# 16-head attention: outputs transposed and normalised in query layout, three shared groups of score passes per unit, q, k and v through VectorE's banks

## The diff under test

The order within a unit becomes: `open` of the first half beside two `mx`; `pv`; the second half's mask product; `st` of the first half beside `open` of the second; the fills that VectorE empties; `st` of the second half beside two `mx`; the fills that ScalarE empties. `sum` and `rb`, GpSimd's spreading and adding go. `tr` turns a group's unnormalised outputs and sums to query layout, VectorE inverts and multiplies there into AN, and once a batch `tb` turns AN back into AT for `out`. The projections v (both layers) and k and q (layer 3) are emptied by VectorE in place of ScalarE; v's bias is added there. Cut from the diff are removed constants and semaphores, the layout of `wo` (now its plain rows) and the ring counters that follow from the rest.

```diff
@@ -1007,16 +1005,15 @@
     if rope:
         places = {-18: [("xn", b)], -17: [("cT", b)], -16: [("xT", b)],
                   -15: [("k", b, 0)], -14: [("kp", b, 0)], -13: [("q", b, 0)], -12: [("qp", b, 0)],
-                  -9: [("k", b, 1)], -8: [("kp", b, 1), ("KQ", b, 0)], -7: [("q", b, 1)], -6: [("qp", b, 1)],
+                  -9: [("k", b, 1)], -8: [("kp", b, 1)], -7: [("q", b, 1), ("KQ", b, 0)], -6: [("qp", b, 1)],
                   -11: [("v", b, 0)], -5: [("v", b, 1)]}
     else:
         places = {-16: [("xn", b)], -14: [("cT", b)], -13: [("xT", b)], -12: [("k", b, 0)], -11: [("q", b, 0)],
                   -8: [("KQ", b, 0)], -7: [("k", b, 1)], -5: [("q", b, 1)], -3: [("v", b, 0)], 1: [("v", b, 1)]}
-    rest = [(-4, ("KQ", b, 1)), (-4, ("KB", b, 0)), (-1, ("KQ", b, 2)), (3, ("KQ", b, 3)), (5, ("KB", b, 1))]
+    rest = [(-4, ("KQ", b, 1)), (-3, ("KB", b, 0)), (-1, ("KQ", b, 2)), (2, ("KQ", b, 3)), (5, ("KB", b, 1))]
     rest += [(4 * s - 1, ("QB", b, s)) for s in range(NHG)]
-    rest += [(4 * s + 4 + LAG, ("sum", b, s)) for s in range(NHG)]
-    rest += [(4 * s + 5 + LAG, ("rb", b, s)) for s in range(NHG)]
-    rest += [(30, ("out", b, 0)), (32, ("out", b, 1))] if rope else [(23, ("out", b, 0)), (24, ("out", b, 1))]
+    rest += [(4 * s + 4 + LAG, ("tr", b, s)) for s in range(NHG)]
+    rest += [(20 + LAG, ("tb", b)), (22 + LAG, ("out", b, 0)), (24 + LAG, ("out", b, 1))]
     return [(u, step) for u, own in places.items() for step in own] + rest
 
 
@@ -1036,21 +1033,20 @@
     for u in range(start, max(max(first), total + LAG) + 1):
         b, s, kc = u // per, u // T % NHG, u % T
         v, w = u + LEAD, u - LAG
-        gaps, load = ([], []), [PV_COST if 0 <= w < total else 0.0, 0.0]
-        for step in first.pop(u, []):
-            at = int(load[1] < load[0])
-            gaps[at].append(step)
-            load[at] += STEP_COST.get(step[0], 0.0)
-        for p in range(2):
-            unit_in = 0 <= u < total
-            steps += [("open", b, s, kc, p)] if unit_in else []
-            steps += [("mx", v // per, v // T % NHG, v % T, 2 - 2 * p + e) for e in range(2)] if 0 <= v < total else []
-            steps += [("st", b, s, kc, p)] if unit_in else []
-            if p == 0 and 0 <= w < total:
-                steps.append(("pv", w // per, w // T % NHG, w % T))
-                if w % T == T - 1:
-                    steps.append(("oc", w // per, w // T % NHG))
-            steps += gaps[p]
+        extras = first.pop(u, [])
+        within = [x for x in extras if x[0] in FILL_D]
+        behind = [x for x in extras if x[0] not in FILL_D]
+        maxima = [("mx", v // per, v // T % NHG, v % T, j) for j in (2, 3, 0, 1)] if 0 <= v < total else []
+        unit_in = 0 <= u < total
+        values = []
+        if 0 <= w < total:
+            values.append(("pv", w // per, w // T % NHG, w % T))
+            if w % T == T - 1:
+                values.append(("oc", w // per, w // T % NHG))
+        steps += ([("open", b, s, kc, 0)] if unit_in else []) + maxima[:2] + values
+        steps += [("mask", b, s, kc, 1), ("st", b, s, kc, 0), ("open", b, s, kc, 1)] if unit_in else []
+        steps += within
+        steps += ([("st", b, s, kc, 1)] if unit_in else []) + maxima[2:] + behind
     assert not first
     return steps
 
@@ -1062,8 +1058,8 @@
     F32R = mybir.dt.float32r
     NPT = 6
     steps = narrow_schedule(rope)
-    fill_a = ("cT", "xT", "KQ", "KB", "QB", "v", "st") + (() if rope else ("k", "q"))
-    fill_d = ("mx", "sum", "rb", "out") + (("k", "kp", "q", "qp") if rope else ())
+    fill_a = ("cT", "xT", "KQ", "KB", "QB", "tb", "st")
+    fill_d = FILL_D
     with ExitStack() as ctx:
         def sb(name, shape, dt=F32):
             return ctx.enter_context(nc.sbuf_tensor(pre + name, shape, dt))
@@ -1092,12 +1088,12 @@
-        OS, AT, odd = sb("OS", [P, 2, S]), sb("AT", [P, 2, 2, S]), sb("odd", [P, S])
-        RS, RW = sb("RS", [P, 2, T * NGRP]), sb("RW", [P, 2, T * NGRP, NCOL])
+        OS, AN, AT = sb("OS", [P, 2, S]), sb("AN", [P, 2, T, INNER]), sb("AT", [P, DC, S])
+        RS = sb("RS", [P, 3, T, NGRP])
...
@@ -1171,26 +1162,6 @@
                     row = x_rows(b, 0, T).rearrange("p (t d) -> p t d", d=D)
                     nc.gpsimd.tensor_tensor(row, row, bob[:, :].unsqueeze(1).to_broadcast([P, T, D]),
                                             ALU.add).then_inc(s_ob, 1)
-                elif step[0] == "sum":
-                    b, s = step[1:]
-                    Dv.wait_emptied(pool, step)
-                    if group(b, s) >= 2:
-                        Dv.wait_filled(pool, ("rb", *divmod(group(b, s) - 2, NHG)))
-                    own = slice(NDIM * (s % 2), NDIM * (s % 2 + 1))
-                    nc.gpsimd.tensor_copy(RW[:, s % 2, :, own], RS[:, s % 2, :].unsqueeze(2)
-                                          .to_broadcast([P, T * NGRP, NDIM])).then_inc(s_rw, 1)
-                elif step[0] == "rb" and step[2] % 2 == 1:
-                    b, s = step[1:]
-                    pool.wait_ge(s_odd, b * 2 + s // 2 + 1)
-                    pool.wait_ge(s_even, b * 2 + s // 2 + 1)
-                    both = AT[:, b % 2, s // 2, :]
-                    nc.gpsimd.tensor_tensor(both, both, odd[:, :], ALU.add).then_inc(s_at, 1)
-                elif step[0] == "v" and biased:
-                    b, t2 = step[1:]
-                    A.wait_emptied(pool, step)
-                    own = V[:, b % 2, 2 * t2:2 * t2 + 2, :, 0:NDIM]
-                    nc.gpsimd.tensor_tensor(own, own, bvb[:, :].rearrange("p (h d) -> p h d", d=NDIM).unsqueeze(1)
-                                            .to_broadcast([P, 2, NHEAD, NDIM]), ALU.add).then_inc(s_vb, 1)
@@ -1226,7 +1197,7 @@
             for step in steps:
                 kind, b = step[0], step[1]
                 ring = A if kind in fill_a else Dv if kind in fill_d else None
-                if kind == "open":
+                if kind == "open" or kind == "mask" and masked:
                     step = ("st",) + step[1:]
                     ring = A
                 if ring is not None:
@@ -1281,23 +1252,23 @@
...
-                elif kind in ("open", "st"):
+                elif kind == "mask" and masked or kind in ("open", "st"):
                     s, kc, p = step[2:]
                     if kc == 0 and p == 0:
                         A.wait_emptied(pe, ("KB", b, s // 2))
                         A.wait_emptied(pe, ("QB", b, s))
                     keys = slice(kc * P, (kc + 1) * P)
-                    if kind == "open" and masked:
+                    if masked and (kind, p) in (("open", 0), ("mask", 1)):
                         for e in range(2):
                             mm(out[:, e, :], g.ident_b[:, :], mbT[:, kc, :], start=True, stop=False)
-                    for e in range(2):
+                    for e in range(2 if kind != "mask" else 0):
                         rows = slice(NCOL * (2 * p + e), NCOL * (2 * p + e + 1))
                         if kind == "open":
                             mm(out[:, e, :], KQA[rows, s, 0, keys], KQA[rows, s, 1, :], start=not masked, stop=False)
@@ -1307,69 +1278,52 @@
                         last.then_inc(A.filled, 1)
                 elif kind == "pv":
                     s, kc = step[2:]
-                    if biased:
-                        pe.wait_ge(s_vb, 2 * b + kc // 2 + 1)
-                    else:
-                        A.wait_emptied(pe, ("v", b, kc // 2))
+                    Dv.wait_emptied(pe, ("v", b, kc // 2))
                     A.wait_emptied(pe, ("st", b, s, kc, 1))
                     if kc == 0 and group(b, s):
                         pe.wait_ge(s_os, group(b, s))
-                    values = V[:, b % 2, kc, :, :].rearrange("p h c -> p (h c)")
                     for j in range(NGRP):
-                        c0 = (s * NGRP + j) * NCOL - NDIM * (s % 2)
-                        last = mm(bank_o[NCOL * j:NCOL * (j + 1), :], values[:, c0:c0 + NCOL],
+                        h = s * NGRP + j
+                        last = mm(bank_o[NCOL * j:NCOL * (j + 1), :], V[:, b % 2, kc, h, :],
                                   PT[:, (2 * unit(b, s, kc) + j // 2) % NPT, j % 2, :], start=kc == 0, stop=kc == T - 1)
                     last.then_inc(s_pv, 1)
-                elif kind == "sum":
+                elif kind == "tr":
                     s = step[2]
                     pe.wait_ge(s_os, group(b, s) + 1)
                     for qc in range(T):
-                        last = mm(out[:, 0, qc * NGRP:(qc + 1) * NGRP], OS[:, s % 2, qc * P:(qc + 1) * P],
-                                  g.ident[:, NDIM * (1 - s % 2):P:NCOL], start=True, stop=True, skip_group_check=True)
+                        last = turn(out[:, 0, qc * P:(qc + 1) * P], OS[:, s % 2, qc * P:(qc + 1) * P], g.ident[:, :])
                     last.then_inc(Dv.filled, 1)
-                elif kind == "rb":
-                    s = step[2]
```

(116 more changed lines are left out.)

## The computation

```python
def _L3_xattn_ref(q, kv, w_q, b_q, w_kv, b_kv, w_out, b_out):
    H, D = (16, 16)
    qp = (q @ w_q + b_q).reshape(B, Nq, H, D).transpose(0, 2, 1, 3)      # layer 2: rotary on q and k, no biases
    kvp = (kv @ w_kv + b_kv).reshape(B, Nkv, 2, H, D).transpose(2, 0, 3, 1, 4)
    kp, vp = (kvp[0], kvp[1])
    attn = jnp.einsum('bhqd,bhkd->bhqk', qp, kp) * SCALE                 # layer 2: masked
    attn = jax.nn.softmax(attn, axis=-1)
    out = jnp.einsum('bhqk,bhkd->bhqd', attn, vp)
    out = out.transpose(0, 2, 1, 3).reshape(B, Nq, C)
    return out @ w_out + b_out

x = x + jnp.tanh(g_xattn[3]) * _L3_xattn_ref(_layernorm(x, axis=-1), ctx_1024, ...)
```

## Where the time went without the edit

| | |
|---|---|
| median of 3 runs | 6695.36 us (6693.67 to 6696.62) |
| profiled execution | 6687.49 us, span 6685.7 us |
| busy over the span | PE 5570.6 (83%), PEld 3312.0, DVE 4454.9 (67%), ACT 2612.2 (39%), POOL 1462.4 (22%) |
| layer 2's 16-head attention | about 4080 to 4910 us of the span |
| layer 3's | about 5550 to 6200 us |
| layer 3's, 5760 to 5780 us | PE 19.32, PEld 9.39, DVE 11.43, ACT 13.44, POOL 5.46 us busy |

### Its profile

The page is one execution under the profiler, slowest core; times in us unless marked ns, Lnnn a source line. Parts: engine busy times, 40 slices in busy tenths (PEclk is TensorE's granted clock), DMA queues, the critical chain, the costliest instruction groups (busy, mean ns, idle before and its releaser), DMA issues. The chain is left out here.

```text
span 6685.7 us, 85782 instructions
## 1 busy us (share of the span) xinstructions
PE 5570.6 (83%) x26122; PEld 3312.0 (50%) x26256; DVE 4454.9 (67%) x9752; ACT 2612.2 (39%) x3855; POOL 1462.4 (22%) x1109
## 2 busy tenths in 40 slices
PE   5888888887878888687858886999979998999787
PEld 2333333333333443465637763444448884444676
DVE  6667667666566666777867776555557776566777
ACT  2444434444255555111112221444444444666222
POOL 2334433333023333122202222111100002221000
PEclk9999999999989999899979997999989998999899
DMA  1000000000000000000030000000010000000000
GB/s 51 4 3 3 3 3 0 3 3 4 11 13 6 3 6 3 13 1 1 1 113 0 0 0 29 7 4 7 1 43 0 0 0 21 7 7 1 24 0 25
DMA packets 75736, 71.43 MB, mean 11 GB/s; under 512 B 12402, under 2 KB 70835, under 8 KB 75251
## 3 DMA queue, kind: packets, MB, share of 16 engines
q1 hardware_dynamic: 75508, 68.83, 3.4%
HBM read 64.62 MB, written 4.19 MB: 10 GB/s over the span
## 5 line engine op out<-in xcount | busy, mean ns | idle before, releaser
L543 POOL TENSOR_TENSOR l0x_SU<-l0x_SU,l0x_PT 128x512 f32<-128x512 f32 x384 | 512.6, 1355 | 416.3 <-ACT l0x_PT L769 413.7
L1490 DVE CUSTOM_DVE_ANT_0 l2x_masked_scores<-l2x_d,l2x_mbn 128x512 bf16<-128x512 f32 x512 | 332.0, 689 | 215.5 <-PE l2x_d L1289 211.8
L1493 DVE TENSOR_REDUCE l3x_negm<-l3x_d 128x1 bf16<-128x512 f32 x512 | 328.9, 688 | 187.9 <-PE l3x_d L1289 184.5
L919 DVE TENSOR_REDUCE l0x_mpart<-l0x_d 128x1 f32<-128x512 f32 x528 | 341.8, 685 | 124.4 <-PE l0x_d L609 74.0
L769 ACT ACTIVATE l0x_PT<-l0x_a 128x512 f32<-128x512 f32 x512 | 292.3, 597 | 312.9 <-PE l0x_a L634 282.2
L1392 ACT ACTIVATE l2x_PT<-l2x_a 128x1024 f32<-128x1024 f32 x256 | 262.3, 1025 | 332.6 <-PE l2x_a L1305 331.2
L1392 ACT ACTIVATE l3x_PT<-l3x_a 128x1024 f32<-128x1024 f32 x256 | 262.2, 1025 | 134.7 <-PE l3x_a L1305 126.5
L2718 PE MATMUL l1c_d<-l1f_XS,l1c_CT 128*128 128x256 f32 x1024 | 257.3, 402 | 58.8 <-DVEq L2225 39.3
L632 PE MATMUL l0x_a<-l0x_QA,l0x_KHI 128*128 128x512 f32 x512 | 256.8, 502 | 58.4 <-ACT l0x_PT L769 58.4
L648 PE MATMUL l0x_o<-l0x_PT,l0x_V 128*64 128x512 f32 x1024 | 293.5, 659 | 7.7 <-ACT l0x_OS L774 7.7
L2364 ACT ACTIVATE l1a_LC<-l1a_LC 128x512 f32<-128x512 f32 x134 | 84.6, 631 | 547.3 <-DVEq L2307 547.3
(11 more groups left out here) (528 smaller groups left out, 15068.7 us busy)
## 6 DMA issues: line engine op xcount, KB each, us to landing
l1b_EW<-in_L_expert_w SPq DMA_DIRECT2D x16, 1024.0 KB, 8.9
l0x_CN<-in_ctx SPq DMA_DIRECT2D x9, 512.0 KB, 3.9
l1x_CN<-in_ctx SPq DMA_DIRECT2D x9, 512.0 KB, 3.9
X<-in_x SPq DMA_DIRECT2D x1, 4096.0 KB, 14.7
l2x_CN<-in_ctx SPq DMA_DIRECT2D x8, 512.0 KB
l3x_CN<-in_ctx SPq DMA_DIRECT2D x8, 512.0 KB
out<-X SPq DMA_DIRECT2D x1, 4096.0 KB, 13.5
l2f_HF<-in_L_W SPq DMA_DIRECT2D x6, 512.0 KB, 5.1
```

What stands on the lines that cost most here:

```text
L543: nc.gpsimd.tensor_tensor(total, so_far, PT[:, i % NPT, :], ALU.add).then_inc(s_su, 1)
L919: ins = nc.vector.tensor_reduce(mpart[:, k:k + 1], out[:, :], AX.X, ALU.max)
L1490: nc.vector.tensor_tensor_reduce(masked_scores[:, Dv.at[step] % 3, :], bank, mbn[:, qc, :], -1.0, 3e38, ALU.add, ALU.min, least).then_inc( ...
L1493: nc.vector.tensor_reduce(least, bank, AX.X, ALU.max, negate=True).then_inc(Dv.emptied, 1)
```

## Timing with the edit

New time over old: 1.0107, so slower.

The changed kernel takes 6769.13 us (median of 4, 6762.37 to 6774.71) against 6695.99 us, a ratio of 1.0107 with a 95% interval of 1.0089 to 1.0124: slower by 73 us, where 6548 us was forecast.

What follows compares the result with a forecast made beforehand. TensorE was taken to bound both 16-head stages; 236 us removed less 89 us added gave 147 us less, so about 6548 us, range 6480 to 6620.

Steps and rivals of the forecast that it cites:

- the turning and normalising in query layout: Both 16-head attention stages: dropping sum, broadcast and GpSimd's copy of the inverses, with transposes added, was to save 152 us.
- a removed group: Each unit of both attention stages: three score groups in place of two shared and two single ones, 84 us less.
- waits and bunching: Both attention stages: waits for the exponential, bunched fills and a fuller VectorE ring were to add 89 us.
- The bottleneck: Both 16-head stages: TensorE bounds the time, busy 59.04 of 60 us shown, so removed TensorE work counts.
- 95 us of products: 64 head groups: sum and broadcast of the inverses go, 113 us, less 18 us for added transposes: 95 us net.
- 33 us of waiting for GpSimd: Both attention stages: TensorE's wait for GpSimd's copy of the inverses, 12.9 us for 25 groups, goes: 33 us less.
- 24 us of low clock behind that wait: After the wait for GpSimd's copy TensorE runs at the lower clock; estimated 1.5 us in each of 16 batches.
- 256 x 0.33 = 84 us: Score groups: a group starts 0.33 us before the next work; 128 units in each of two stages save 84 us.
- about 5 units of 16, 64 us: First half's score buffer: about 0.8 us waiting for the exponential where no VectorE-bound fill stands inside the unit; 64 us more.
- 25 us for bunched fills: Bunched fills behind the unit and the fuller VectorE ring (v, k, q) may cost some 25 us more.
- the strongest way to slower: Exponential's wait hits all 256 units, third shared group does not overlap: +205 against -152 us, near 6750 us; slower 0.05.

## Review

### Why the prediction was wrong

The forecast was 147 us less, from two parts: the turning and normalising in query layout, 152 us less, and the new order with the fuller banks of VectorE, 84 us less for a removed group and 89 us more for waits and bunching, so 5 us more. The runs took the parts one by one: the turning gave 101 us less, the order and the banks together 173 us more. So 51 us of the miss of 220 lie in the turning and 168 in the order.

**The bottleneck was right, and the turning was right in kind but too large.** The forecast was that TensorE bounds both stages, and that the new turning takes off 95 us of products, net, 33 us of waiting for GpSimd and 24 us of low clock behind that wait. Run alone, with the order of steps and ScalarE's part in the projections as before, the turning took the kernel from 6696.6 to 6596.0 us. By TensorE's steps, from start to start and without the waits, it removes 77 us of turning (131.4 us of both stages became 53.9): the removed products had been priced by their busy time, 2.31 us for a head group, but their steps take 2.05, since busy times of neighbours overlap in the profile. It removes 42 us of waiting for GpSimd, and the other products became 15 us shorter, 8 us of it the values' product, which stands behind that wait. But TensorE's waits for ScalarE rose by 40 us, from 24.8 to 65.2 in both stages, and the forecast had put nothing there.

**The step that failed: "256 x 0.33 = 84 us" for the shared group.** I had read a group's price as the step from one group to the next, 0.33 us, and taken it as the price of a group wherever it stands. The trace of the kernel before held two groups side by side in each half unit, so 0.33 was half of a stretch of two. Alone between products that use all rows, a group costs 0.44 us. The change made four groups in two stretches into three groups, in three stretches wherever a fill stands between the second and the third: 4 x 0.33 = 1.32 us against 3 x 0.44 = 1.32 us. The table sums TensorE's steps over each whole stage, from start to start, without waits over 0.15 us; the last two columns are the changed kernel with the old order of steps put back, and with VectorE's fills moved behind the third group.

| us | before | changed | order put back | fills behind third group |
|---|---|---|---|---|
| score groups, layer 2 | 180.1 | 196.9 | 178.7 | 157.3 |
| score groups, layer 3 | 188.8 | 215.3 | 187.9 | 179.1 |
| stretches, both layers (count) | 509 | 637 | 509 | 506 |
| waits for ScalarE, layer 2 | 13.8 | 69.4 | 23.1 | 61.6 |
| waits for ScalarE, layer 3 | 11.1 | 73.6 | 25.6 | 70.4 |

The groups cost 17 + 26 = 43 us more than before, where 84 us less were forecast: 127 of the 220 us by which the forecast missed. They cost more, not just the same, because VectorE's banks ran out: with a fill of 0.69 us on VectorE ahead of the next maxima, a maximum waited for its bank, left its group and ran on its own. In the changed kernel's layer 2:

```profile
4519.81 0.50 PE L1260 MATMUL l2x_d<-l2x_KQA 32*128 32x512 f32 x1
4520.57 0.50 PE L1260 MATMUL l2x_d<-l2x_KQA 32*128 32x512 f32 x1 [0.26 <-DVE l2x_negm L1442]
4521.00 1.07 PE L1287 MATMUL l2x_o<-l2x_PT,l2x_V 128*32 128x512 f32 x8
```

From 4519.81 to 4521.00 this group takes 1.19 us where a whole one takes 0.44: a wait of 0.26 us costs 0.75, since the late maximum stands alone for another 0.43. In layer 2, 37 first groups were torn so (a median of 0.93 us without the wait), and in layer 3, 32 first groups that followed a third group directly lost both their maxima (a median of 1.66 us without waits for the two groups, where an unbroken pair takes 0.67). An estimate from these medians is 18 + 32 = 50 us; without it the groups would have cost about as much as before. Moving VectorE's fills behind the third group joined two stretches, kept most maxima in their groups (those that start beside no score product fell from 61 to 26 in layer 2 and from 106 to 39 in layer 3, where the kernel before has 26 and 27) and took 114 us off, with the same work. How the 114 us divide between the joined stretches and the mended groups was not tested apart.

The Trainium skill has the rule, in TensorEngine Tiling (Array Packing), Key Properties: "Mode switching requires drain: Changing tiling mode (not just tile) drains the TensorE". It gives no price. The trace agrees with it: the steps of 0.44 us for one group alone and 0.66 or 0.67 us for two come out as a fixed 0.21 us for each stretch of products in 32-row bands and 0.22 for each group.

**The waits were seen, and their count was low.** I had expected the first half's score buffer to be wanted too early in about 5 units of 16, 64 us, and 25 us for bunched fills. TensorE's waits for ScalarE alone rose by 118 us from the kernel before to the changed one (56 in layer 2, 62 in layer 3), 94 of them by the order. Taking only half of the exponentials, which leaves out half of the softmax's work, took 76 us off the changed kernel and 15 us off the kernel with the old order, so the buffer's turn is a cause and not only a place where time shows. What I had not counted is that fills emptied by ScalarE stand behind both score buffers: the step for q (QB) ends on a copy that queues behind an exponential still running, and the next mask then waits for it, 25.2 us in layer 2 (8.9 us with the old order).

**The main cause, outright.** The order of steps within a unit costs 186 us: with the old order, and everything else as changed, the kernel took 6583.5 us, the changed one 6769.1. By the stages' spans it is 87 us in layer 2 and 83 in layer 3. Of these 170 us, 94 are more waiting for ScalarE (143.0 us against 48.7 in both stages), and by the steps of the table 46 lie in the score groups; the rest is spread over other products and waits (k and q 5 us, the values and outputs of layer 3 another 9, some of them at the lower clock). The turning's 102 us and the 8 us of VectorE's banks, both by the stages' spans, could not pay for it. The untouched stages ahead of layer 2 took 17 us longer in the profiled execution, and no run shows why.

The forecast had named the strongest way to slower: no gain from the third shared group and a wait for the exponential in all 256 units, near 6750 us, inside a chance of 0.05. The measured 6769.1 us lie near it. Its first half came true. Its number was partly luck: order and banks cost 173 us where it had 205, and the turning gave 101 where it had 152.

### What to carry to other kernels

Price a small product by the stretch it stands in, not by the step to its neighbour: before removing one, count how often TensorE changes from products in row bands to products on all rows, before and after. For each buffer, list what stands between its fill and its next use; a new order can keep every product and still leave only 0.34 us where the reader needs 1.02. Keep a free bank for every product that has to start inside a group, since one late product costs the group again. When a change has independent parts, each may have its own sign: here one was worth 1.5% and the other cost 2.8%, and only the sum was slower.

### What the runs showed of the hardware

- Products of 32 rows in different bands, 512 columns, at the full granted clock: a group alone between products of other forms takes 0.44 us, two groups in a row 0.66 (four products and then two) or 0.67 (four and four). Two stretches joined save 0.21 us.
- A product that misses its group by a short wait stands alone: 0.26 us of waiting came to 0.75 us.
- In layer 2 of the changed kernel TensorE waited again and again for at most 1.2 us, and the granted clock was 1.00 from 4200 to 4890 us. In layer 3 it fell after two waits of 0.88 and 0.77 us that lay 0.7 us apart: it was 0.57 on average from 5754 to 5758 us, so for the most part at the lower of its two levels (1.2 and 2.4 GHz), and the values' product took 1.80 us where it takes 1.06. In the kernel before the same followed one wait of 2.58 us: 0.57 from 4508 to 4512 us, and 1.93 us for that product.
